# Third stage: the next chunk's input normalisation on ScalarE, its statistics inside VectorE's waits, another order on TensorE

**Trace summary.** The page is one execution under the profiler, slowest core; times in us unless marked ns, Lnnn a source line. Parts: engine busy times, 40 slices in busy tenths (PEclk is TensorE's granted clock), DMA queues, the critical chain, the costliest instruction groups (busy, mean ns, idle before and its releaser), DMA issues.

```text
span 1785.2 us, 21293 instructions
## 1 busy us (share of the span) xinstructions
PE 1559.3 (87%) x6854; PEld 1140.5 (64%) x6854; DVE 1239.5 (69%) x2347; ACT 620.9 (35%) x891; POOL 530.3 (30%) x498
## 2 busy tenths in 40 slices
PE   5779998768696877865799999999999999999998
PEld 4643443335463545554688888887888788887787
DVE  5554774677778787773566777777777777777776
ACT  2213546232323333231212333343343433434332
POOL 1001212000101011016573334454445544455432
PEclk8856998878797979877899999999999999999999
DMA  3310001000000000000201444455544554455544
GB/s 113 124 37 0 0 0 51 0 1 1 12 1 12 0 12 10 3 13 5 79 30 52 141 139 120 121 149 138 142 113 128 149 137 141 109 134 147 137 128 104
DMA packets 53231, 130.79 MB, mean 73 GB/s; under 512 B 18626, under 2 KB 36930, under 8 KB 48628
## 3 DMA queue, kind: packets, MB, share of 16 engines
q1 hardware_dynamic: 26308, 96.94, 14.8%
q0 software_dynamic: 26880, 33.31, 11.3%
HBM read 104.76 MB, written 28.08 MB: 74 GB/s over the span
## 4 chain that ended last, share of the span: by engine, by line
PE 53%; DVE 27%; issue 13%; ACT 4%; POOL 2%; DVEq 1%; POOLq 0%; ACTq 0%
PE ps L329 8%; PE ps L331 8%; PE ps L330 8%; DVE w_lo L1324 6%; PE ps L1579 5%; PE ps L1501 4%; PE ps L1541 4%; DVE prod_t L1357 4%; PE ps L1393 3%; PE ps L1465 3%; DVE w L1324 3%; PE ps L1556 3%; DVE hid_hi L1359 2%; PE ps L1451 2%; DVE u_lo L1370 2%
## 5 line engine op out<-in xcount | busy, mean ns | idle before, releaser
L329 PE MATMUL ps<-u_hi,w_hi 128*128 128x512 f32 (+1 forms) x814 | 328.2, 403 | 16.1 <-DVE w L1324 13.5
L639 POOL DMA_INDIRECT acc<-e_rows,scatter_ids x124 | 210.8, 1700 | 395.2 <-DVE e_rows L1344 366.8
L330 PE MATMUL ps<-u_lo,w_hi 128*128 128x512 f32 (+1 forms) x814 | 322.4, 396 | 0.0
L331 PE MATMUL ps<-u_hi,w_lo 128*128 128x512 f32 (+1 forms) x814 | 322.2, 396 | 0.0
L1722 PE MATMUL ps<-w,hid_hi 128*128 128x512 f32 x888 | 298.3, 392 | 0.0
L855 ACT ACTIVATE act_t<-ps 128x512 f32<-128x512 f32 x222 | 132.2, 595 | 372.7 <-PE ps L331 372.7
L1357 DVE TENSOR_TENSOR prod_t<-act_t,ps 128x512 f32<-128x512 f32 x222 | 152.0, 685 | 135.8 <-ACT act_t L855 134.7
L1724 PE MATMUL ps<-w,hid_lo 128*128 128x256 f32 x740 | 208.1, 281 | 0.0
L329 PEld LDWEIGHTS ps<-u_hi,w_hi 128*128 128x128 f32 x814 | 153.5, 189 | 64.1 <-issue 26.6
L1722 PEld LDWEIGHTS ps<-w,hid_hi 128*128 128x128 f32 x888 | 163.9, 187 | 36.1
L331 PEld LDWEIGHTS ps<-u_hi,w_lo 128*128 128x128 f32 x814 | 153.3, 188 | 36.8
(11 more groups left out here) (259 smaller groups left out, 2272.5 us busy)
## 6 DMA issues: line engine op xcount, KB each, us to landing
raw_w<-e_w SPq DMA_DIRECT2D x32, 1416.0 KB, 6.0
raw_w<-e_w SPq DMA_DIRECT2D x32, 768.0 KB, 7.5
xT<-x_cols SPq DMA_DIRECT2D x6, 512.0 KB, 5.6
h<-x_rows SPq DMA_DIRECT2D x6, 512.0 KB, 6.3
u_dram<-x SPq DMA_DIRECT2D x6, 512.0 KB, 2.6
acc<-h SPq DMA_DIRECT2D x6, 512.0 KB, 2.7
out<-acc SPq DMA_DIRECT2D x5, 512.0 KB, 7.5
x_rows_g<-u_dram,gather_ids POOLq DMA_INDIRECT x124, 2.8
```

The source lines that it names most:

```text
L329: nc.tensor.matmul(outp, st_hi, mv_hi, start=start, stop=False)
L330: nc.tensor.matmul(outp, st_hi, mv_lo, start=False, stop=False)
L331: return nc.tensor.matmul(outp, st_lo, mv_hi, start=False, stop=stop)
L639: nc.gpsimd.indirect_dma_start(acc, bass.IndirectOffsetOnAxis(ap=scatter_ids[:, n:n + 1], axis=0), e_rows[:, t, :], None, compute_op=ALU.a ...
```

**Timings so far.**

| what | value |
|---|---|
| median of 3 runs | 1786.94 us (1783.3 to 1787.55) |
| the profiled execution's own time | 1787.48 us |
| its span in the profile | 1785.2 us |
| TensorE busy with matmuls | 1559.3 us (87%) |
| VectorE busy | 1239.5 us (69%) |
| ScalarE busy | 620.9 us (35%) |
| GpSimd busy | 530.3 us (30%) |
| mean granted clock of TensorE | 0.915 of full speed |

**Task.**

```python
h = h + _L0_ffn_ref(_layernorm(h))      # FP4 blocks of 16, silu(gate) * up, down
h = h + _L1_attn_ref(_layernorm(h))     # the "circuit"
# ...
def fp4_quant_dequant(x):               # of rows, weights and the hidden values
    scale = max(max(abs(block)) / 6, 1e-12)
    return grid_round(block / scale) * scale
# ...
def _L1_attn_ref(x):
    x1 = layer_norm(x + cumprod(cos(x by 16)), gamma1, beta1)
    q = cumprod(cos(x1[..., :16]))
    return layer_norm(x1 + relu(q @ w1.T + b1) @ w2.T + b2, gamma2, beta2)
```

**Patch.** The next chunk's rows are normalised by ScalarE instead of VectorE, in the round before, between `silu(3)` and the copy of `hidden(2)`; GpSimd computes the shift that this needs. ScalarE's magnitudes of the normalised rows go in front of the last two `relu` copies. The statistics of the next chunk, which stood between `product(1)` and `product(2)` on VectorE, are split: `bn_stats` stands inside `product(1)` and `bn_aggr` inside `product(2)`, each where VectorE waits for the magnitudes. On TensorE the order `hidden(1), gate_up(3), down(1), w2(0), hidden(2), down(2)` becomes `hidden(1), down(1), gate_up(3), hidden(2), w2(0), down(2)`. The ordering semaphore of GpSimd is replaced by one for each kind of norm.

```diff
-ACT_NORMS = ("y1", "z2")
+ACT_NORMS = ("x3", "y1", "z2")
...
 GpSimd
+            def scale_norm(kind, c):
+                nm = norms[kind]
+                pool.wait_ge(s["var_" + kind], c + 1)
+                ins = nc.gpsimd.tensor_tensor(nm["rstd"][:, :], nm["var_eps"][:, :], neg_half[:, :], ALU.pow)
+                if kind in ACT_NORMS:
+                    ins.then_inc(s["scale_" + kind], 1)
+                    pool.wait_ge(s["scale_" + kind], c + 1)
+                    ins = nc.gpsimd.tensor_tensor(shift[kind][:, :], neg_mean[kind][:, :], nm["rstd"][:, :], ALU.mult)
+                ins.then_inc(s["rstd_" + kind], 1)
...
 ScalarE
+            def input_norm(c):
+                normalise("x3", xa, c).then_inc(s["xn_ready"], 1)
+
+            def input_span(c):
+                span(PER * c + 1, xe[:, :, :], xa[:, :, :])
...
                 if X:
-                    span(PER * i + 1, xe[:, :, :], xa[:, :, :])
                     act.wait_ge(s["xqT_ps"], i + 1)
...
                     silu(3)
+                    if x_follows(i, X):
+                        if Z:
+                            act.wait_ge(s["gate_used"], z + 1)
+                        input_norm(i + 1)
                     hidden(2)
                     tile_span(i, 3)
                 if Y:
                     relu(4)
                     relu(5)
                 if X:
                     hidden(3)
+                if x_follows(i, X):
+                    input_span(i + 1)
                 if Y:
                     relu(6)
                     relu(7)
 
+            input_norm(0)
+            input_span(0)
             pipeline(act, step)
...
 VectorE
-            def quantise(dst, e, cc, nb, n):
+            def quantise(dst, e, cc, nb, n, meanwhile=None):
...
                 V.tensor_tensor(v(dst), v(dst), wide(am), ALU.mult).then_inc(s["scaled"], 1)
+                if meanwhile is not None:
+                    meanwhile()
                 dve.wait_ge(s["span_ready"], n)
...
                 if X:
-                    od.step(normalise("x", tiles(xa), tiles(hx), "rstd_x", i + 1))
+                    dve.wait_ge(s["xn_ready"], i + 1)
                     ins = quantise(flat(xa), flat(xe), flat(xc), 64, PER * i + 1)
...
-                for t in range(1, CT):
-                    if t == 2 and x_follows(i, X):
-                        chunk_stats(i + 1)
-                    if X:
-                        product(i, t)
+                if X:
+                    ahead = x_follows(i, X)
+                    product(i, 1, (lambda: tile_stats(i + 1)) if ahead else None)
+                    product(i, 2, chunk_stats if ahead else None)
+                    product(i, 3)
...
 TensorE
                     hidden(1)
+                    down(1)
                     gate_up(3)
-                    down(1)
+                    hidden(2)
                 if Y:
                     w2(0)
                 if X:
-                    hidden(2)
                     down(2)
```

More of the change, by code:

```diff
@@ L61 @@
 AHEAD = 4
-NORMS = ("x", "y1", "z1", "z2", "y2")
-ACT_NORMS = ("y1", "z2")
+NORMS = ("x", "x3", "y1", "z1", "z2", "y2")
+ACT_NORMS = ("x3", "y1", "z2")
 EPS = 1e-5
@@ L302, in tower @@
         w1p_zeroed wT_ps wT_free w1p_hi w1p_ready xq_ready xqT_ps xqT_ready gu_ready silu_ready gu_used
-        scaled span_ready hq_ready hqT_ps hqT_ready dn_ready pool_order tc_free turns_ready y1_normed red_ready cos_ready
+        scaled span_ready hq_ready hqT_ps hqT_ready dn_ready xn_ready tc_free turns_ready y1_normed red_ready cos_ready
         qc_ready qcT_ps qcT_ready rel_ps rel_ready w2_ready
@@ L311, in tower @@
         names += [f"{what}_{kind}" for kind in NORMS for what in ("var", "rstd")]
+        names += [f"scale_{kind}" for kind in ACT_NORMS]
         s = {n: sem(n) for n in names}
@@ L582, in scatter_after @@
                     scatter(range(7, 8))
[L584 to L588, removed]
+            def scale_norm(kind, c):
[7 more added lines that the diff above has]
+                ins.then_inc(s["rstd_" + kind], 1)
             def step(i, X, Y, Z):
                 for kind, there, c in (("y1", Y, i - 1), ("z1", Z, i - 2), ("z2", Z, i - 2), ("y2", Y, i - 1),
-                                       ("x", x_follows(i, X), i + 1)):
+                                       ("x3", x_follows(i, X), i + 1)):
                     if not there:
                         continue
[L595 to L602, removed]
+                    scale_norm(kind, c)
                     scatter_after(i, kind)
-            pool.wait_ge(s["var_x"], 1)
-            nc.gpsimd.tensor_tensor(nm["rstd"][:, :], nm["var_eps"][:, :], neg_half[:, :], ALU.pow).then_inc(s["rstd_x"], 1)
+            scale_norm("x3", 0)
             pipeline(pool, step)
@@ L1079, in _, with product @@
             tiles = lambda b: lambda t: b[:, t, :]
-            def product(c, t):
+            def product(c, t, meanwhile=None):
                 n = CT * c + t
@@ L1088, in product @@
                 dve.wait_ge(s["gu_used"], n + 2)
-                ins = quantise(f, flat(xe)[:, 0:FI], flat(xc)[:, 0:FI], FI // BLK, PER * c + t + 2)
+                ins = quantise(f, flat(xe)[:, 0:FI], flat(xc)[:, 0:FI], FI // BLK, PER * c + t + 2, meanwhile)
                 if t > 0:
@@ L1289, in step, with tile_stats, chunk_stats @@
                     V.tensor_tensor(qc_pack[:, :, 64:64 + HD], cs, qc_pack[:, :, 0:HD], ALU.subtract).then_inc(s["qc_ready"], 1)
-                for t in range(1, CT):
-                    if t == 2 and x_follows(i, X):
-                        chunk_stats(i + 1)
-                    if X:
-                        product(i, t)
-            def chunk_stats(c):
-                norm_stats("x", tiles(h[:, bass.ds(c * CT, CT), :]), "var_x")
-            chunk_stats(0)
+                if X:
[3 more added lines that the diff above has]
+                    product(i, 3)
+            def tile_stats(c):
+                for t in range(CT):
+                    ins = V.bn_stats(norms["x3"]["stats"][:, t, :], h[:, bass.ds(c * CT + t, 1), :].rearrange("p a d -> p (a d)"))
+                od.step(ins, s["waited"])
+            def chunk_stats():
+                nm = norms["x3"]
+                for t in range(CT):
+                    ins = V.bn_aggr(nm["mv"][:, t, :], nm["stats"][:, t, :])
+                od.step(ins)
+                V.tensor_scalar(neg_mean["x3"][:, :], nm["mv"][:, :, 0], -1.0, None, ALU.mult)
+                V.tensor_scalar(nm["var_eps"][:, :], nm["mv"][:, :, 1], EPS, None, ALU.add).then_inc(s["var_x3"], 1)
+            tile_stats(0)
+            chunk_stats()
             step(0, True, False, False)
@@ L1305, in _ @@
             with dve.Fori(2, CHUNKS - 1) as i:
-                od.enter(i - 2, 55)
+                od.enter(i - 2, 54)
                 step(i, True, True, True)
```

**Effect.** Run time stayed within half a per cent, up by 0.38%.

The kernel after takes 1793.71 us (median of 8 runs, 1789.89 to 1795.93) against 1787.46 us before (8 runs): ratio 1.0038, 95% interval 1.0027 to 1.0048. It is slower by about 6.3 us. The profiled execution took 1793.64 us, its span is 1791.8 us.

The account below looks back on a forecast made before the run. VectorE, then TensorE, was taken to bound each third-stage round. Steady rounds summed to 0; the first round's 1.1 us gain and about 1 us lost ahead of it gave 0 to -1 us overall: 1786 us, range 1780 to 1791.

Parts of the forecast that it names:

- the work taken from VectorE: Steady round, third stage: statistics (1.40 us) and normalisation (1.37 us) lie in TensorE's half, so removing them only lengthens VectorE's wait.
- the reordering: TensorE, steady round: the 0.90 us wait before down(2) goes, and about 0.9 us comes back before down(1).
- the sum for a full round: Steady round of the third stage: -0.9 us before down(2) plus 0.9 us before down(1) gives 0.
- strongest way to the slower side: Gap before down(1) drops TensorE's clock; gate_up(3) takes 7.19 us, not 4.89; four rounds 9 us, 1796 us; slower 0.13.
- about 1 us lost for the first normalisation: Ahead of the first round: 2.07 us on ScalarE against about 1.4 on VectorE, plus a GpSimd shift.
- the first round was to win about 1.1 us: First round's tail, bounded by VectorE without circuit work: normalisation of 1.38 us leaves its path, worth about 1.1 us once.

**Why the prediction was wrong.**

The prediction was 1786 us, with a range of 1780 to 1791 and a chance of 0.67 that the time stays within 0.3%. Measured were 1793.71 us, 0.38% slower. Two causes share the loss about evenly: a wait of TensorE, moved in front of `down(1)`, behind which its granted clock fell to half, and the first normalisation, which stood behind two weight copies in ScalarE's program. Edits to the changed kernel show it: with chunk 0's normalisation moved ahead of ScalarE's weight copies it took 1790.48 us, with TensorE's order of before it took 1790.55 us, and with both 1787.41 us, ratio 1.0003 [0.9994, 1.0012] to the kernel before.

- Right: the work taken from VectorE lay in the half of a round that TensorE bounds. In the full rounds TensorE still ends last, and VectorE's wait for it grew (from 2.7 us to 3.7).
- Right: the reordering moves a wait of 0.90 us from `down(2)` to `down(1)`, and without the clock that comes to nothing. In the one full round without a fall, 80.65 us against 81.58 before, the 0.93 us of difference are those of `gate_up(2)` (6.22 us against 7.19), in which the clock came up earlier.
- Wrong: the sum for a full round, which took 0.9 us off in front of `down(2)`, added 0.9 us in front of `down(1)` and came to 0. The two waits are equal in length and not in effect. At `down(1)` TensorE's granted clock fell from 1.00 to 0.50 behind the wait in three of the four full rounds of the changed kernel, and `down(1)` took up to 4.68 us instead of 3.05. The four full rounds took 3.03 us more than before. The main proof: the new order alone in the kernel before took 1797.47 us against 1787.17, the medians (ratio 1.0046 [1.0032, 1.0061]), and with matmuls of no use in that wait the clock stayed at 1.00 there and the four full rounds went from 335.60 us to 326.88. The loss does not come every time: three of the twelve executions with the new order alone took under 1790 us, at a mean granted clock of 0.915 where the others had 0.907 to 0.909. The prediction had the fall of the clock as its strongest way to the slower side, at 1796 us with a chance of 0.13 for slower in all, and left it out of the sum. Its size was over-stated for this kernel: four drops through all of `gate_up(3)` were priced at 9 us, and three drops ended within `down(1)`. In the kernel before with the new order, two drops did run on into `gate_up(3)` (6.93 us instead of 4.99).
- Wrong: about 1 us lost for the first normalisation. The prediction counted the operation's time on the other engine and the shift on GpSimd, and not where it stands in ScalarE's program. ScalarE's program had two weight copies (2.56 and 1.47 us) ahead of it, which were of no use to TensorE yet, and the first `xqT` copy came 5.20 us later. Of these, 3.58 us went away when the normalisation was put ahead of the copies; of the other 1.62 us, 1.36 are the longer operation and the shift, near the forecast.
- Mis-sized: the first round was to win about 1.1 us by the normalisation that left VectorE and won 2.23 in the kernel after. So of the 5.20 us about 3 stay lost. What gave the other 1.1 us was not tried alone.
- Open: the fourth stage, whose code is the same, takes 2.1 us more (925.4 against 923.3 us). In the trace its clock comes up 5.0 us after its start instead of 2.9, and there is one stretch of 3.4 us at half clock, 22 us into it. All four traces with TensorE's new order have that stretch, 22 to 23 us in, filled wait or not, and the three with the old order don't. With the old order back in the changed kernel the stretch is gone, but the clock comes up after 6.2 us, and the stage still takes 924.5 us. What ties either to the change wasn't tried.
- Open in part: why some rounds were spared. In the changed kernel, in the one with the normalisation put first and in the kernel before with the new order, 15 rounds have both waits, 5 of them without a fall. In those five `gate_up(2)`, inside which the clock comes up, took 6.09 to 6.23 us; in the ten with a fall it took 6.28 to 6.83. So the fall went with a clock that had come up later; why, the runs do not show.

The Trainium skill, "TensorE: Matmul & The Clock Gate", section "A second HAM failure mode: psum-queue depth-cycling", describes a kernel in which short idle times of TensorE between groups of matmuls make its clock swing between half and full. The traces here agree in that the clock swings between these two levels around short waits: 0.86 and 0.90 us, within 3.5 us of each other, stand ahead of each fall behind `down(1)`'s wait. The same two waits stand in five rounds without a fall, so here they did not suffice; that the second was needed is shown by filling it.

**What to carry to other kernels.**

Equal waits on TensorE are not exchangeable: one moved to where the engine had just waited, soon after its clock came up, dropped the clock here for 3.4 or 10.2 us. Which of the two, the wait just before or the clock's late rise, matters more was not separated. So look at the granted clock around the new place of a wait, not only at its length. When an operation moves to another engine, read that engine's program ahead of its first instance too: at the start of a stage it may stand behind work that nobody waits for yet. A forecast that names a mechanism and its price should give it a share in the sum when the change creates just its condition.

**What the runs showed of the hardware.**

- A wait of 0.90 us ahead of `down(1)`, with one of 0.86 us shortly before it (1.7 us of work between them), was followed by the half clock in three of four full rounds, and in four of four in the trace of the new order alone. In the round ahead of the full ones, with the same two waits, it was not, in either trace. The same 0.90 us ahead of `down(2)`, in the full rounds of the kernel before 14 us after the last wait, was never followed by it.
- Where the clock fell behind this wait it stayed down for 3.4 us (three times in the kernel after, twice in the kernel before with the new order) or for 10.2 us (twice in the latter), though TensorE was busy once the wait was over: at 503 to 506 us it worked 1.00 of each microsecond at clock 0.50, and so it did at 581 to 582 and 588 to 589 us in the longer fall.
- Filling the wait kept the clock at 1.00 there in four of four full rounds.
- One kernel's executions can differ by the clock they were granted: with the new order alone nine of twelve had a mean clock of 0.907 to 0.909 and three 0.915, and the three were the shortest, under 1790 us.
